# First dispatch of a fused MoE, attention, MoE kernel: batches of one tile instead of two

### Which function is being tuned?

```python
def ffn(x):                       # x is layer-normalised, [8192, 128]
    shared = (silu(x @ gate.T) * (x @ up.T)) @ down.T
    probs = sigmoid(x @ router_w.T + routing_bias)
    scores, indices = top_k(probs, 2)
    scores = scores / sum(scores)
    w = zeros(t, 8).at[token, indices].add(scores)
    g = silu(einsum('th,ehi->tei', x, gate_w)); u = einsum('th,ehi->tei', x, up_w)
    return shared + einsum('tei,eih,te->th', g * u, down_w, w)

x = x + 0.5 * ffn(layernorm(x))
x = x + attention(layernorm(x))   # 32 sequences of 256, phi(q) (phi(k)^T v) Wo + bo
x = x + 0.5 * ffn(layernorm(x))
```

### What was edited?

`BATCHES[0]` becomes sixteen batches of one tile, like `BATCHES[1]`. So the widest batch, `MOST`, is 4 groups of 128 tokens instead of 8, the slot table of the first FFN counts 128 cells instead of 72, and the slots at which a tile's picks are loaded and added are computed from single tiles. The end of the slot table, which stood in the branch for a pair's second tile, is moved out of it, on TensorE and on VectorE.

```diff
-BATCHES = (((0,), (1,)) + tuple((t, t + 1) for t in range(2, TILES, 2)),
-           tuple((t,) for t in range(TILES)))
+BATCHES = (tuple((t,) for t in range(TILES)),) * 2
 MOST = max(len(b) for b in BATCHES[0]) * SUB
...
                     if len(ts) > 1:
                         gate_up_tile(f, ts[1])
-                        if not ahead:
-                            tables(f)
                         down_shared(f, ts[0])
+                    if not ahead:
+                        tables(f)
...
                     if len(ts) > 1:
                         multiply_tile(f, ts[1])
-                        if not ahead:
-                            slot_table(f, TABLE_PARTS, TABLE_STEPS)
                         add_shared(f, ts[0])
+                    if not ahead:
+                        slot_table(f, TABLE_PARTS, TABLE_STEPS)
```

### What did one profiled run look like?

One profiled execution on the slowest core, in us unless ns is written; L12 is line 12 of the kernel. 1 busy time (PEld: TensorE's weight loads), 2 busy tenths in 40 slices (PEclk: granted clock), 3 DMA queues, 4 the chain that ended last, 5 costly groups with the idle time before them and its releaser, 6 DMA issues.

```text
span 1053.9 us, 17877 instructions
## 1 busy us (share of the span) xinstructions
PE 751.7 (71%) x5201; PEld 685.3 (65%) x5201; DVE 575.7 (55%) x1811; ACT 488.7 (46%) x898; POOL 543.4 (52%) x576
## 2 busy tenths in 40 slices
PE   3565666636877877778678878778658777788873
PEld 3554555525777877778567767667548777777763
DVE  7755544432445555556587767666644445555543
ACT  3532323103555554545656556554316555455451
POOL 1555565553554545555236456455544555555544
PEclk9687777767999989999989899898879899999997
DMA  9111111122242333333101011011122344444443
GB/s 282 51 62 61 49 41 35 39 79 72 74 116 67 119 108 117 110 119 101 55 21 39 31 34 36 31 37 34 39 82 79 95 117 129 138 136 136 132 121 110
DMA packets 61633, 87.84 MB, mean 83 GB/s; under 512 B 12834, under 2 KB 43428, under 8 KB 61540
## 3 DMA queue, kind: packets, MB, share of 16 engines
q1 hardware_dynamic: 44260, 51.02, 16.8%
q0 software_dynamic: 17280, 35.69, 10.3%
HBM read 43.75 MB, written 42.91 MB: 82 GB/s over the span
## 4 chain that ended last, share of the span: by engine, by line
PE 45%; issue 17%; DVE 14%; another core or an unknown queue 12%; ACT 7%; SPq 2%; DMA 2%; POOL 1%; ACTq 1%; POOLq 0%; DVEq 0%
PE y_bank L832 10%; PE g_bank L694 5%; PE u_bank L696 4%; PE g_bank L696 4%; PE g_bank L695 4%; PE u_bank L694 4%; PE u_bank L695 4%; PE route_bank L807 2%; ACT send L540 2%; PE tr_bank L708 2%; PE tr_bank L807 2%; ACT xT_hi L601 1%; PE y_bank L759 1%; DVE xT_lo L1265 1%
## 5 line engine op out<-in xcount | busy, mean ns | idle before, releaser
L489 POOL DMA_INDIRECT y_rows<-send,y_to x284 | 274.5, 967 | 253.6 <-DVE send L1284 167.9
L477 POOL DMA_INDIRECT x_rows<-send,send_to x256 | 248.6, 971 | 226.4 <-DVE number_weight L1126 107.6
L1274 DVE TENSOR_TENSOR h<-silu_g,u_bank 128x512 f32<-128x512 f32 x142 | 97.5, 686 | 166.6 <-ACT silu_g L607 83.2
L832 PE MATMUL y_bank<-w_dn,h 128*128 x1136 | 160.7, 287 | 28.7 <-DVE h L1274 28.7
L593 ACT ACTIVATE slot_gu<-w_gu 128x1024 fp32r x142 | 150.3, 1058 | 41.2 <-issue 40.7
L832 PEld LDWEIGHTS y_bank<-w_dn,h 128*128 128x128 f32 x1136 | 147.6, 202 | 33.3 <-issue 33.3
L694 PE MATMUL g_bank<-xT_hi,slot_gu 128*128 128x256 f32 x284 | 95.8, 337 | 74.1 <-DVE xT_lo L1265 62.9
L694 PEld LDWEIGHTS g_bank<-xT_hi,slot_gu 128*128 128x128 f32 x284 | 56.8, 200 | 85.4 <-DVE xT_lo L1265 73.6
L531 ACT ACTIVATE silu_g<-g_bank 128x512 f32<-128x512 f32 x64 | 37.9, 597 | 122.2 <-PE u_bank L696 54.6
L1284 DVE TENSOR_TENSOR send<-y_bank,send 128x256 f32<-128x256 f32 x142 | 59.7, 421 | 62.5 <-PE y_bank L832 44.9
L607 ACT ACTIVATE silu_g<-g_bank 128x512 f32<-128x512 f32 x142 | 82.9, 584 | 20.2 <-remote 14.8
(11 more groups left out here) (204 smaller groups left out, 1690.0 us busy)
## 6 DMA issues: line engine op xcount, KB each, us to landing
send<-x_rows SPq DMA_DIRECT2D x142, 130.0 KB
y_pair<-y_rows SPq DMA_DIRECT2D x32, 512.0 KB
y_rows<-send,y_to POOLq DMA_INDIRECT x284
x<-x_in SPq DMA_DIRECT2D x16, 256.0 KB, 7.2
x_rows<-send,send_to POOLq DMA_INDIRECT x256
out<-x SPq DMA_DIRECT2D x16, 256.0 KB
w_raw<-w_experts SPq DMA_DIRECT2D x9, 256.0 KB
x_rows<-pad SPq DMA_DIRECT2D x16, 130.0 KB
```

Source lines behind the costliest of these rows:

```text
L477: pool.indirect_dma_start(x_rows, bass.IndirectOffsetOnAxis(ap=send_to[b % SEND_TO_RING][:, w, k:k + 1], axis=0), send[ring_of(f, t)][:, w ...
L489: pool.indirect_dma_start(y_rows, bass.IndirectOffsetOnAxis(ap=y_to[k][:, j:j + 1], axis=0), y_out[k][:, j, :], None).then_inc(y_sent[k], 16)
L832: last = pe.matmul(y_bank[par][:, j * P:(j + 1) * P], h[par][0][:, c * ROWS + j * P:c * ROWS + (j + 1) * P], w_dn[:, bass.ds(e, 1), c, :]. ...
L1274: dve.tensor_tensor(h[par][0][:], silu_g[par][:], u_bank[par][:], ALU.mult).then_inc(slot_h_done, 1)
```

### What were the times without the change?

| what | value |
| --- | --- |
| median of 3 runs | 1060.41 us (1058.21 to 1063.69) |
| profiled execution | 1055.65 us, span 1053.9 us |
| mean granted TensorE clock | 0.879 of full speed |
| PE, busy | 751.7 us (71% of the span) |
| DVE, busy | 575.7 us (55%) |
| POOL, busy | 543.4 us (52%) |
| ACT, busy | 488.7 us (46%) |
| first dispatch, scatters of POOL | 128, 962/967/1304 ns (min/median/max) |

### Faster or slower?

Run time went up by 0.81%.

The kernel after takes 1072.5 us in the median of 26 runs, the kernel before in the same comparison 1061.8 us: the ratio is 1.0081 (95% interval 1.0056 to 1.0106), so the change costs 0.8%. An execution falls into one of two states, a fast and a slower one, and the ratio compares the means of the fast runs alone, while the medians are of all. The profiled execution took 1067.96 us (span 1066.2 us) against 1055.65 us (1053.9 us).

The account below looks back on a forecast made before the run. POOL's scatters in the first dispatch were taken as the bound: from 26 us, 15 turns of 12.6 us put the last tile's start at 215 us and end at 225 us, 17 us sooner, giving 1044 us, range 1024 to 1065 us.

Parts of the forecast that it names:

- POOL sat idle for some 53 us: First dispatch: POOL idle about 53 us, nearly all waiting for a batch to be routed; what POOL's end gains, the kernel gains.
- the pace of single tiles: First dispatch: single tiles hold 12.6 us a turn, so the last tile's scatters start at 215 us, ending 17 us sooner.
- an average share of the normaliser: Turn from tile 0 to tile 1: about 1.2 us of normaliser instead of 3.4 us, making 14.3 us into 12.1 us.
- added 0.6 us: Single-tile turn in the first dispatch: 0.6 us for splitting an expert's weights, on top of 12.1 us.
- halting matmuls under POOL's scatters: First dispatch: TensorE issues haltingly, VectorE waits 4.56 us for ranks; pace 14.3 us, kernel 1069 us; slower had chance 0.12.
- 10.2 us less of scatters behind the last routing: End of first dispatch: eight scatters instead of sixteen stand behind the last routing, 10.2 us less.
- the seven more routings: VectorE, first dispatch: seven more routings, each of 26 steps at about 0.2 us, some 5.2 us.

### Why was the prediction wrong?

The prediction was 1044 us, faster by 1.5%; the kernel became slower by 0.8%.

**What it had right.** POOL issues 128 scatters in the first dispatch at 1.27 us each, the slots wait for the last of them, and POOL sat idle for some 53 us waiting for routed batches. In the kernel after the scatters cost the same and the slots still wait for them. One reading was off without entering the sum: it took POOL's 194.6 us from the first scatters of tile 0 to those of tile 14 for fifteen tiles, 13.0 us each; it is fourteen, 13.9 us each.

**The step that failed: the pace of single tiles.** It took the one single-tile turn in the trace, 14.3 us, put an average share of the normaliser in place of the long one in it, added 0.6 us, and carried the resulting 12.6 us over fifteen turns as if a turn did not depend on what POOL does. Measured were 13.4 us a tile (the last step of the routing goes from 24.07 to 225.45 us), and not evenly: turns of 8.7 us stand beside turns of 17.4 us. By that the last tile was routed 12.4 us later than at 12.6 us a turn. It also let that tile's scatters begin as soon as it is routed; they had to wait some 4 us for those of tile 14. So the last scatter came 1.9 us earlier instead of 17.

**The main cause.** While POOL issues scatters in unbroken rows, the other engines' instruction streams are slowed, and with them the routing that POOL waits for. SyncE instructions that take 18 ns in the median were recorded with up to 697 ns, and in the kernel before TensorE stood idle about 1.2 us between small matmuls. A tile routed in 8.7 us is ready before POOL has finished the 10.2 us of the tile before it, so the two rows join to sixteen scatters and the next turn pays (17.4 and 17.2 us); beside rows of eight a turn still took 11.3 to 14.5 us. The faster feed that single tiles promise is taken back in this way, and POOL's waits for routed rows stayed at 52.2 us. The number that shows it: the changed kernel with a 0.96 us memset on POOL after each four scatters, so with more work for the engine that sets the end, took 0.9883 of the kernel before (0.9825 to 0.9941) where the change alone took 1.0081. Its eleven turns without a normaliser took 9.1 us each instead of 12.3, the four with one 65.8 us in all instead of 66.4; its last scatter started at 221.6 us instead of 238.9, POOL's waits for rows fell to about 6.5 us, and the SyncE instruction that had taken up to 697 ns took at most 28. Whether the length of a row does the harm or the mean pace of the scatters (10.2 us a tile without breaks, 11.8 with them) isn't parted: with the same two memsets behind each eight scatters the ratio was 0.9909 (0.9868 to 0.9949), and those turns took 10.5 us.

The prediction had named halting matmuls under POOL's scatters as its way to slower, with 14.3 us a turn and 1069 us in all, and gave it 12 in 100. The mechanism is much like the one that came, but that 1069 lies near the measured 1072.5 is luck: it had POOL end at 251 us, and POOL ended at 239.9. What made the kernel slower came behind that.

**Why it is slower and not the same: the pads.** The sum counted 10.2 us less of scatters behind the last routing. Tile 15 was routed at 225.6 us instead of the pair at 219.9, and the last burst had been running for 8 us when SyncE began to issue the eight pads (the transfers that fill up each expert's last slot, without which no slot is loaded). So these crept: 18.7 us instead of 11.4. From the last scatter to the first slot load it was 9.3 us instead of 3.6. With pairs throughout and only the last one taken apart the kernel took 1.0023 of before (0.9986 to 1.0060) and showed nearly the same, 8.9 us. In the profiles this turns a last scatter 1.9 us earlier into a first slot 3.8 us later.

At the end of the second dispatch it is the same picture. Its eight pads took 18.6 us instead of 12.1, and from the last scatter to the next load it was 11.2 us instead of 5.5. In all eight kernels that were profiled this goes with how the last two tiles' scatters stand there: where they ran together into one burst, in five kernels, it was 10.8 to 11.5 us; where a wait lay between them, in three, it was 5.0 to 6.8 us. Four of the five kernels with single tiles throughout in the first dispatch ran together, and one of the three with pairs. Each was profiled once, and why the tiles ran together here isn't known. Both tails are read from the profiles; no run changed the pads.

**The rival that fell.** With single tiles, "two batches ahead" is two tiles instead of up to four, and TensorE's wait for normalised rows rose from 14.2 to 60.7 us. That looks like the cause, and isn't: with the normaliser moved ahead the wait fell to 28.8 us and the kernel took 1.0027 (0.9985 to 1.0070); with ScalarE's rows moved ahead as well it fell to 8.1 us, and the kernel took 1.0055 (1.0016 to 1.0093), with its last scatter at 243.3 us and nearly all its bursts of sixteen scatters. A small part for the normaliser is possible.

**What the seven more routings cost.** VectorE became busy for 27 us more. With a short memset on POOL after each four scatters, single tiles took 0.9883 and pairs 0.9852 (0.9816 to 0.9887) of the kernel before, both with the last scatter at about 221.7 us: the added steps are hidden behind POOL, and so is all that the single tiles were to bring. In the kernel with pairs the other engines were still held up (12.4 us for the pads, with instructions of up to 709 ns, against 9.0 us with single tiles); it no longer mattered, as six pairs took 22.8 us each to route, less than the 23.1 us that POOL needs for one.

**What stays open.** Of the 12.3 us between the two profiles 3.8 us are there at the first slot load. Up to the last scatter of the second dispatch the kernel after makes up 1.4 us, and then loses 5.7 us by the second pads. The last 4.3 us lie in the second slot stage and behind it, which run the same instructions in both kernels. That stage, first load to last, takes 239.2 us against 233.4; the others have 235.7 to 239.2 with single tiles and 234.6 and 234.7 with pairs. TensorE's granted clock in it is 0.94 after and 0.96 before, that is, it spent more time at 1.2 GHz instead of 2.4, which goes the same way; why the first half of the kernel should bear on that was not tried. So a part of the 0.8% arises where nothing was changed, and its cause isn't known.

What in the chip makes a sequencer creep was not found either. The Trainium skill, page "Runtime: NRT & Kernel Launch", section "Instruction fetch mechanics", says that each sequencer fetches its instructions through a DMA queue of its own in blocks of 16 KiB, at a cost that is mostly hidden. The trace of the kernel after agrees that instructions come by DMA, in two queues that it names: 45 packets and 0.74 MB in one, 16 KiB each, and 50 packets and 0.41 MB in the other. Between 228 and 243 us, while SyncE crept, it shows no packet in either, so nothing there points to the fetch of instructions as what is held up. And every time here comes from an execution whose spans and clock were recorded: no run shows whether the recording itself has a part in the 0.7 us steps.

### What carries over to other kernels?

When two engines wait for each other's work, don't carry an average turn over to a faster schedule: ask what a faster turn makes the other engine do, and whether the next turn pays for it. An engine whose small instructions all show the same odd duration, or idle time that nothing ends, is being held up from outside; look at what another engine issues in just those microseconds. Where POOL issues long rows of indirect DMAs beside work on the other engines, try a short pause after each four or eight of them before reworking the schedule: after each four it was worth 1.5% in the kernel with pairs and 2% in the changed one here.

### What was unexpected in the hardware?

Rows of sixteen indirect DMAs at 1.27 us slowed the sequencers of other engines. SyncE moved on in steps of about 0.7 us, from 5 to 9 us into the row (from 225.8 us in the kernel before and 227.5 us in the one after, with rows begun at 220.6 and 218.6 us) to some 2.5 us past its end in the kernel after. ScalarE and VectorE waited 62.1 us for a releaser that the profile can't name in the kernel after, and 4.1 us in the same kernel with a pause after each four scatters. In the kernel with single tiles a pause of 0.83 us after each four of them removed this for the eight pads of SyncE (9.0 us instead of 18.7), and one of 1.83 us after each eight (3.10 us between two scatters instead of 1.27) left them at 11.4 us. In the kernel with pairs a pause of 0.70 us after each four left them at 12.4 us, with some instructions still at 0.7 us. The scatters themselves stayed at 0.97 us in the median with breaks or without.
